# Layer 1 attention: the softmax weights turned in 32x32 blocks by VectorE and exchanged through DRAM, in place of TensorE's transposes

## The chip, the cores and the metric

The kernel runs on one core of one Trainium2 chip. The metric is the device time of one execution in microseconds, and a smaller one is better. Before the change it is 2187.76 us, the median of 3 runs (2186.99 to 2188.23).

## What is computed

Two post-norm transformer layers over x of shape (8, 256, 512), in float32. Layer 0 is an attention with 32 heads of 16 and a LoRA-expert projection; layer 1 is an attention with 32 query heads and 8 key/value heads of 128, and a feed-forward with GELU. The change touches layer 1's attention only:

```python
q = (x @ wq).reshape(B, T, 32, 128).transpose(0, 2, 1, 3)
k = (x @ wk).reshape(B, T, 8, 128).transpose(0, 2, 1, 3)
v = (x @ wv).reshape(B, T, 8, 128).transpose(0, 2, 1, 3)
q = q * cos + _rotate_half(q) * sin
k = k * cos + _rotate_half(k) * sin
scores = jnp.einsum('bhtd,bhsd->bhts', q, repeat(k)) / sqrt(128)
att = softmax(where(causal, scores, -inf))
out = jnp.einsum('bhts,bhsd->bhtd', att, repeat(v))
out = out.transpose(0, 2, 1, 3).reshape(B, T, 4096) @ wo
x = layernorm(x + out)
```

## The kernel before

Every engine has its program written out by hand in one block (`attention1`, lines 1380 to 1886), and semaphores alone tie the five programs together. The work is 64 steps: 8 groups g (one key/value head and its 4 query heads, weights loaded and split anew for each group) times 8 batches b. A step handles 256 tokens, in two tiles of 128. float32 products are made from halves: `product` (lines 22 to 26) multiplies high by high, high by low and low by high, so every operand has a high half (ScalarE's copy, fp32r) and a low half (a subtraction by VectorE or GpSimd).

TensorE's step n (`step`, line 1581) has, in this order: `scores(n-1)`, two transposes of the values, 4 products for the first query tile (bank SQ0) and 12 matmuls for the second (banks S0); `project(n)`, 72 matmuls for keys, values and queries; `turn(n-1)`, 12 transposes of the softmax weights p from SBUF into PSUM (lines 1530 to 1539); `rows(n-2)`, 24 matmuls with Wo; `values(n-1)`, 12 matmuls of the turned weights pT with V.

VectorE's step n (`step`, line 1799): `scored(n-1)` takes the low half of an earlier step's outputs (line 1712, two instructions, called outputs 0 and outputs 1 here; outputs 1 also waits for the last score products), the low half of V (line 1722), and 4 + 4 masked minima (line 1734); `keys(n)` rotates the keys (lines 47 to 49, 128x256); `normalised(n-1)` scales the weights (line 1745: 4 tiles of 128x128, the first query tile, and 4 of 128x256); `queries(n, 0)` and `queries(n, 1)` rotate the queries (lines 47 to 49, 128x512); `turned(n-1)` makes the low half of pT (line 1767, three); `accumulate(n-2)` adds two output tiles to Y (line 1773).

ScalarE's step n: outputs' high halves (line 1628), V's (line 1635), the 8 exponentials (line 1640), a copy of v (line 1646), the high halves of k (line 1650), of q (line 1654, two) and of pT (line 1661, three). At a group's start it splits Wk, Wv and Wq, and later Wo (line 1605). GpSimd's step n: adds the two parts of the rotated keys (line 1848) and takes their low half (line 1850), then the same for the queries in two halves (lines 1453 and 1455). At a group's start it takes low halves of the weights (line 1447), VectorE one of them.

SyncE issues the DMAs: x transposed for batches 2 to 7, Wo, and Y (lines 1458 to 1466) when layer 0's last stores are out, then the weights of each group.

The scores of step n+1 cannot begin before the queries of step n+1 are rotated by VectorE, added by GpSimd, copied by ScalarE and subtracted by GpSimd; that is the loop through all engines that the waits make.

## Time and profile before

| | |
|---|---|
| median of 3 runs | 2187.76 us (2186.99 to 2188.23) |
| the profiled execution's own time | 2187.78 us |
| its span | 2186.0 us |
| TensorE | 2129.5 us busy, 97% of the span |
| VectorE | 1502.5 us, 69% |
| ScalarE | 1067.4 us, 49% |
| GpSimd | 739.6 us, 34% |
| TensorE's mean granted clock | 0.991 |

The profile is of one execution of the program. Busy shares are over the whole span; a granted clock of 1.00 is the full speed. PE is TensorE's matmuls, PEld its weight loads, DVE VectorE, ACT ScalarE, POOL GpSimd, and SPq SyncE's queue of DMA issues. Layer 1's attention lies between about 541 and 1814 us of the span. Where an engine's instructions overlap in the listing, the distance from one start to the next tells how long each holds the engine.

### The profile page before, as it was taken

What the parts mean: (1) busy time and instruction counts of PE and PEld (TensorE: products, weight loads), DVE (VectorE), ACT (ScalarE), POOL (GpSimd) and SP (SyncE); (2) the same over time, 40 slices, a digit from 0 to 9 for tenths busy, and PEclk for the clock granted to TensorE, in tenths of its full rate; (3) what the DMA queues carried; (4) which work ended last, traced back from release to release, by engine and by line L of the source; (5) the groups of instructions that cost most, each with busy time, mean ns of one, the idle gap of its engine ahead of it and who ended that gap; (6) DMA issues with size and microseconds to landing.
All of it is one profiled execution on the core that took longest, in us unless ns stands there. A gap on an engine that the chain in (4) does not pass through costs nothing. (4 is left out here: it accounts for less than half of the span.)

```text
span 2186.0 us, 45039 instructions
## 1 busy us (share of the span) xinstructions
PE 2129.5 (97%) x14656; PEld 1868.8 (85%) x14656; DVE 1502.5 (69%) x4832; ACT 1067.4 (49%) x2791; POOL 739.6 (34%) x656
## 2 busy tenths in 40 slices
PE   7899999998999999999999999999999999999998
PEld 5677777766899999999999999999999997888886
DVE  5466666665777778777777777778787895333336
ACT  6888887883444434444445345444444443222222
POOL 5454454422323333324324324234233235110011
PEclk9999999999999999999999999999999999999999
DMA  2121101123500000000000001001000000100002
GB/s 92 40 69 49 48 10 38 39 78 114 229 0 20 30 0 19 29 0 19 29 0 19 29 0 47 1 0 48 0 0 19 0 0 30 30 22 26 19 19 77
DMA packets 19833, 73.06 MB, mean 33 GB/s; under 512 B 2624, under 2 KB 3136, under 8 KB 17600
## 3 DMA queue, kind: packets, MB, share of 16 engines
q1 hardware_dynamic: 19776, 72.36, 9.3%
q8 instruction: 28, 0.46, 0.1%
q14 instruction: 29, 0.24, 0.0%
HBM read 55.57 MB, written 16.78 MB: 33 GB/s over the span
## 5 line engine op out<-in xcount | busy, mean ns | idle before, releaser
L1640 ACT ACTIVATE kept_rows<-kept_rows,a_nmax 128x128 f32<-128x128 f32 (+1 forms) x512 | 227.4, 446 | 63.1 <-DVE a_nmax L1734 61.9
L986 DVE CUSTOM_DVE_ANT_0 kept_weights<-bank,kept_mask 128x256 f32<-128x256 f32 (+1 forms) x512 | 152.1, 353 | 126.7 <-issue 79.5
L1654 ACT ACTIVATE kept_turned_q<-kept_rows 128x256 fp32r<-128x256 f32 x126 | 52.8, 419 | 362.7 <-POOL kept_rows L1453 362.7
L1453 POOL TENSOR_TENSOR kept_rows<-kept_rows,kept_weights 128x512 f32<-128x512 f32 x126 | 163.6, 1298 | 190.4 <-DVE kept_weights L49 190.4
L1848 POOL TENSOR_TENSOR kept_weights<-kept_weights 128x256 f32<-128x256 f32 x63 | 46.6, 740 | 511.3 <-DVE kept_weights L49 511.3
L26 PE MATMUL bank<-a_XT_hi,kept_Wq_lo 128*128 (+1 forms) x768 | 214.4, 279 | 0.0
L25 PE MATMUL bank<-a_XT_lo,kept_Wq_hi 128*128 (+1 forms) x768 | 214.4, 279 | 0.0
L24 PE MATMUL bank<-a_XT_hi,kept_Wq_hi 128*128 (+1 forms) x768 | 214.4, 279 | 0.0
L24 PE MATMUL bank<-a_Wo_hi,kept_turned_q 128*128 128x512 f32 x512 | 206.8, 404 | 0.0
L25 PE MATMUL bank<-a_Wo_lo,kept_turned_q 128*128 128x512 f32 x512 | 201.2, 393 | 0.0
L26 PE MATMUL bank<-a_Wo_hi,a_o_lo 128*128 128x512 f32 x512 | 200.5, 392 | 0.0
L757 ACT ACTIVATE kept_weights<-kept_weights,l_nmax 128x256 f32<-128x256 f32 (+1 forms) x512 | 191.2, 454 | 10.0 <-DVE l_nmax L986 9.4
L1745 DVE TENSOR_SCALAR kept_rows<-kept_rows,a_rinv 128x128 f32<-128x128 f32 (+1 forms) x512 | 169.7, 392 | 4.5
L1712 DVE TENSOR_TENSOR a_o_lo<-bank,kept_turned_q 128x512 fp32r<-128x512 f32 x128 | 88.4, 691 | 94.0 <-ACT kept_turned_q L1628 82.6
L1734 DVE CUSTOM_DVE_ANT_0 kept_rows<-bank,kept_mask 128x128 f32<-128x128 f32 (+1 forms) x512 | 151.1, 352 | 0.0
L24 PEld LDWEIGHTS bank<-a_XT_hi,kept_Wq_hi 128*128 128x128 f32 x768 | 144.3, 188 | 0.0
L25 PEld LDWEIGHTS bank<-a_XT_lo,kept_Wq_hi 128*128 128x128 f32 x768 | 144.3, 188 | 0.0
L26 PEld LDWEIGHTS bank<-a_XT_hi,kept_Wq_lo 128*128 128x128 f32 x768 | 144.3, 188 | 0.0
L1628 ACT ACTIVATE kept_turned_q<-bank 128x512 fp32r<-128x512 f32 x128 | 69.1, 590 | 126.2 <-PE bank L26 126.2
L1767 DVE TENSOR_TENSOR a_pT_lo<-bank,a_pT_hi 128x512 fp32r<-128x512 f32 x192 | 120.7, 685 | 12.8 <-ACT a_pT_hi L1661 12.7
L24 PE MATMUL bank<-kept_turned_q 128*128 128x256 f32 (+1 forms) x384 | 128.2, 334 | 0.0
L26 PE MATMUL bank<-kept_turned_q 128*128 128x256 f32 (+1 forms) x384 | 122.1, 318 | 0.0
(352 smaller groups left out, 6612.9 us busy)
## 6 DMA issues: line engine op xcount, KB each, us to landing
kept_stage<-w_attn SPq DMA_DIRECT2D x7, 1536.0 KB, 6.1
kept_stage<-w_attn SPq DMA_DIRECT2D x8, 1024.0 KB, 4.8
kept_raw<-w_ffn SPq DMA_DIRECT2D x8, 513.0 KB, 3.5
kept_rows<-xT SPq DMA_DIRECT2D x8, 512.0 KB, 5.7
l_X<-x SPq DMA_DIRECT2D x8, 512.0 KB, 3.9
x<-l_X SPq DMA_DIRECT2D x16, 256.0 KB, 2.0
x2T_hi<-kept_stage SPq DMA_DIRECT2D x8, 512.0 KB, 4.3
x2T_lo<-kept_stage SPq DMA_DIRECT2D x8, 512.0 KB, 5.2
```

The source lines that it names most:

```text
L24: pe.matmul(out, w[0], x[0], start=first, stop=False)
L25: pe.matmul(out, w[0], x[1], start=False, stop=False)
L26: return pe.matmul(out, w[1], x[0], start=False, stop=last)
L757: act.activation(t, t, ACT.Exp, bias=nmax[:, st, j:j + 1], scale=-1.0).then_inc(exp_done, 1)
L986: dve.tensor_tensor_reduce(t, src, msk, -SCALE, BIG, ALU.add, ALU.min, nmax[:, st, j:j + 1]).then_inc(masked, 1)
L1453: eng.tensor_tensor(q32[:, hs, :], q32[:, hs, :], tmp[:, hs, :], ALU.add).then_inc(q_rot, 1)
L1628: act.activation(o[0][:, 2 * i:2 * i + 2, :], bank[:, Q0 + i, :].rearrange("p (h s) -> p h s", h=2), ACT.Copy).then_inc(o_hi, 1)
L1640: act.activation(t, t, ACT.Exp, bias=nmax[:, j:j + 1], scale=-1.0, accum_out=rsum[:, j:j + 1]).then_inc(exp_done, 1)
L1712: dve.tensor_tensor(dst, bank[:, Q0 + i, :].rearrange("p (h s) -> p h s", h=2), o[0][:, 2 * i:2 * i + 2, :].bitcast(F32), ALU.subtract).th ...
L1734: dve.tensor_tensor_reduce(t, src, msk, -SCALE, BIG, ALU.add, ALU.min, nmax[:, j:j + 1]).then_inc(masked, 1)
L1745: dve.tensor_scalar(t, t, rinv[:, half * HG + h:half * HG + h + 1], None, ALU.mult).then_inc(p_ready, 1)
L1767: dve.tensor_tensor(pT[1][:, c], bank[:, S0 + i, :], pT[0][:, c].bitcast(F32), ALU.subtract).then_inc(pT_lo, 1)
```

## The change

The softmax weights of all steps but the last are no longer transposed by TensorE. VectorE turns them in blocks of 32x32 inside SBUF (`blocks_turned`, three instructions, each over 128x512 numbers, into `blocks`). A DMA writes the 128x1536 result to DRAM (`p_blocks`), and four DMAs, one for each 32 partitions, read it back so that the blocks stand in transposed order (into the low half's buffer of pT). ScalarE copies the high half out of it (`blocks_high`, from SBUF), and VectorE subtracts in place (`blocks_low`, both operands in SBUF). The matmuls of `values` read pT with its blocks in another order.

Because of the way over DRAM, values are computed a step later: TensorE's step n has scores(n-1), project(n), rows(n-3), values(n-2). V gets two slots. The outputs and the accumulation follow, each a step later. The 4 scalings of the first query tile move from VectorE to ScalarE (`normalised`). The first-tile scores wait for `q_rot` and no longer for `q_lo`. SyncE's loads of x transposed for batches 3 to 7 and of Y come behind the first exchange, and the weights' loads behind an exchange in each group. `blocks` uses the space that the first feed-forward weights and b2 are loaded into at the end, so that load comes last. The last step keeps TensorE's transposes. The loops are unrolled by two.

```diff
@@ -1399,17 +1399,23 @@
         XT1 = turned_k[:].rearrange("p (a k t) -> p a k t", a=2, k=KT)
         Wo = pair("Wo", [P, HG, D])
         q32, q, tmp, k32, k = rotated_views(turned_q, rows_t, weights)
-        V = tuple(turned_q[:, i * S:(i + 1) * S].rearrange("p (t d) -> p t d", t=TT) for i in range(2))
+        V = (tuple(turned_q[:, i * S:(i + 1) * S].rearrange("p (t d) -> p t d", t=TT) for i in range(2)),
+             tuple(q[0][:, 2 * i:2 * i + 2, 0:P] for i in range(2)))
         p = rows_t[:, HG * S:HG * S + 3 * HG * P].rearrange("p (h t) -> p h t", h=HG)
         pT = pair("pT", [P, 3 * HG * P])
+        BL, NB = 32, 3 * HG
+        p_sent = blocks.rearrange("p (s c q) -> p c s q", s=P // BL, c=NB)
+        p_lines = p_blocks.rearrange("(a s) (b r) -> b s a r", s=BL, b=P // BL)
+        pT_by_block = tuple(t[:].rearrange("p (a c q) -> p c a q", a=P // BL, c=NB) for t in pT)
...
+        xt_in = {b: sem(f"xt_in{b}") for b in (2, 3)}
+        raw_in, p_out, pT_in = sem("raw_in"), sem("p_out"), sem("pT_in")
+        XT_LOADS = 32 * (B - 3) + 16
...
         @block.sync
         def _(sp):
-            for b in range(2, B):
-                sp.wait_ge(x2T_stored, 32 * (b + 1))
-                for half, src in zip(XT, (x2T_hi, x2T_lo)):
-                    sp.dma_start(half[:, b - 2].bitcast(F32), src[:, b]).then_inc(xt_in[min(b, 3)], 16)
-                if b == 2:
-                    sp.dma_start(raw[:, 0:QO], wa[:, 0, KV + QO:]).then_inc(raw_in, 16)
-                if b == 2:
-                    sp.dma_start(Y[:], x2).then_inc(y_in, 16)
-            sp.dma_start(raw1[:], w_ffn[:, 0, 0:raw1.shape[1]]).then_inc(ffn_in, 16)
-            sp.dma_start(b2[:], b2_row.partition_broadcast(P)).then_inc(ffn_in, 16)
-            with sp.Fori(1, G) as g:
+            def blocks_out(m):
+
+                sp.wait_ge(p_turned, 3 * m + 3)
+                if m > 0:
+                    sp.wait_ge(pT_in, 64 * m)
+                sp.dma_start(p_blocks, blocks).then_inc(p_out, 16)
+
+            def blocks_in(m):
+
+                sp.wait_ge(p_out, 16 * m + 16)
+                if m > 0:
+                    sp.wait_ge(o_done, 2 * m)
+                for i in range(P // BL):
+                    dst = pT[1][i * BL:(i + 1) * BL, :].bitcast(F32).rearrange("p (a r) -> p a r", a=P // BL)
+                    sp.dma_start(dst, p_lines[i]).then_inc(pT_in, 16)
+
...
+            load_xT(2)
+            sp.dma_start(raw[:, 0:QO], wa[:, 0, KV + QO:]).then_inc(raw_in, 16)
+            blocks_out(0)
+            blocks_in(0)
+            for b in range(3, B):
+                load_xT(b)
+            sp.dma_start(Y[:], x2).then_inc(xt_in[3], 16)
+            for m in range(1, STEPS - 1):
+                blocks_out(m)
+                blocks_in(m)
+                if m % B == 2 and m // B + 1 < G:
+                    load_qkv(m // B + 1)
+                if m % B == B - 1:
+                    load_wo(m // B + 1)
+            sp.dma_start(raw1[:], w_ffn[:, 0, 0:raw1.shape[1]]).then_inc(xt_in[3], 16)
+            sp.dma_start(b2[:], b2_row.partition_broadcast(P)).then_inc(xt_in[3], 16)
+            sp.wait_ge(xt_in[3], XT_LOADS + 32)
...
-                    if h % 2 == 0 and (not isinstance(n, int) or n >= 2):
-                        pe.wait_ge(o_lo, 2 * n - 3 + h // 2)
+                    if h % 2 == 0 and (not isinstance(n, int) or n >= 3):
+                        pe.wait_ge(o_lo, 2 * n - 5 + h // 2)
...
-                pe.wait_ge(k_lo, m + 1)
-                pe.wait_ge(q_lo, 2 * m + 2)
-                pe.wait_ge(pT_lo, 3 * m)
+                pe.wait_ge(k_rot, m + 1)
+                pe.wait_ge(q_rot, 2 * m + 2)
+                pe.wait_ge(masked, 8 * m)
                 for h in range(HG):
                     mm = pe.matmul(bank[:, SQ0, h * P:(h + 1) * P], q32[:, h, 0:P], k32[:, 0:P], start=True, stop=True)
                 mm.then_inc(s_done, 1)
+                pe.wait_ge(k_lo, m + 1)
+                pe.wait_ge(q_lo, 2 * m + 2)
...
-            def values(m, last=False):
...
                     pe.wait_ge(pT_lo, 3 * m + 1 + i)
-                    if not last:
-                        pe.wait_ge(q_parts, 2 * m + 3 + i)
-                    product(pe, bank[:, Q0 + i, :], halves(V, slice(None), 0), halves(pT, slice(None), slice(i * 512, i * 512 + 512)),
-                            True, False)
+                    if not isinstance(m, int) or m < STEPS - 2:
+                        pe.wait_ge(q_parts, 2 * m + 5 + i)
+                    if by_block:
+                        x = tuple(t[:, 4 * i:4 * i + 4] for t in pT_by_block)
+                        out = bank[:, Q0 + i, :].rearrange("p (c a q) -> p c a q", c=4, q=BL)
...
+                    product(pe, out, halves(v, slice(None), 0), x, True, False)
...
-            def step(n, b, g, g_rows):
+            def step(n, b, g, g_rows, odd):
                 if not isinstance(n, int) or n >= 2:
                     scores(n - 1)
                 project(n, b, g)
-                turn(n - 1)
+                if not isinstance(n, int) or n >= 3:
+                    rows(n - 3, g_rows)
                 if not isinstance(n, int) or n >= 2:
-                    rows(n - 2, g_rows)
-                values(n - 1)
-
-            step(1, 1, 0, 0)
+                    values(n - 2, odd)
+
+            step(1, 1, 0, 0, 1)
...
+            step(2, 2, 0, 0, 0)
+            pe.wait_ge(xt_in[3], XT_LOADS)
+            step(3, 3, 0, 0, 1)
+            with pe.Fori(2, B // 2) as i:
+                step(2 * i, 2 * i, 0, 0, 0)
+                step(2 * i + 1, 2 * i + 1, 0, 0, 1)
...
             scores(STEPS - 1)
+            rows(STEPS - 3, G - 1)
+            values(STEPS - 2, 0)
+            turn(STEPS - 1)
             rows(STEPS - 2, G - 1)
-            turn(STEPS - 1)
-            values(STEPS - 1, last=True)
+            values(STEPS - 1, 1, by_block=False)
...
+            def normalised(m):
+                act.wait_ge(rinv_done, 2 * m + 1)
+                for h in range(HG):
+                    t = p[:, h, 2 * P:3 * P]
+                    act.activation(t, t, ACT.Copy, scale=rinv[:, h:h + 1]).then_inc(p_ready, 1)
...
-            def turned(m):
+            def blocks_high(m):
+                act.wait_ge(pT_in, 64 * m + 64)
+                if not (isinstance(m, int) and m == 0):
+                    act.wait_ge(o_done, 2 * m)
                 for i in range(3):
-                    act.wait_ge(p_turned, 3 * m + 1 + i)
-                    if i == 0 and not (isinstance(m, int) and m == 0):
-                        act.wait_ge(o_done, 2 * m)
+                    c = slice(4 * i, 4 * i + 4)
+                    act.activation(pT_by_block[0][:, c], pT_by_block[1][:, c].bitcast(F32), ACT.Copy).then_inc(pT_hi, 1)
...
-            def step(n):
+            def step(n, odd):
+                if not isinstance(n, int) or n >= 3:
+                    outputs(n - 3)
+                softmax(n - 1, 1 - odd)
+                projected(n)
+                normalised(n - 1)
                 if not isinstance(n, int) or n >= 2:
-                    outputs(n - 2)
-                softmax(n - 1)
-                projected(n)
+                    blocks_high(n - 2)
                 keys(n)
-                if isinstance(n, int) and n == 1:
-                    turned(n - 1)
-                    queries(n, 0)
-                else:
-                    queries(n, 0)
-                    turned(n - 1)
+                queries(n, 0)
...
-            def normalised(m):
-                for half in range(2):
-                    c = slice(half * HG, half * HG + HG)
-                    dve.wait_ge(exp_done, 8 * m + 4 * half + 4)
-                    dve.reciprocal(rinv[:, c], rsum[:, c]).then_inc(rinv_done, 1)
-                    dve.wait_ge(rinv_done, 2 * m + half + 1)
+            def normalised(m, half):
+                c = slice(half * HG, half * HG + HG)
+                dve.wait_ge(exp_done, 8 * m + 4 * half + 4)
+                dve.reciprocal(rinv[:, c], rsum[:, c]).then_inc(rinv_done, 1)
+                dve.wait_ge(rinv_done, 2 * m + half + 1)
+                if half:
                     for h in range(HG):
-                        t = p[:, h, 0:2 * P] if half else p[:, h, 2 * P:3 * P]
-                        dve.tensor_scalar(t, t, rinv[:, half * HG + h:half * HG + h + 1], None, ALU.mult).then_inc(p_ready, 1)
...
+            def blocks_turned(m):
+
+                dve.wait_ge(p_ready, 8 * m + 8)
+                if not (isinstance(m, int) and m == 0):
+                    dve.wait_ge(p_out, 16 * m)
+                for c, keys_of in ((slice(0, 8, 2), slice(2 * P, 3 * P)), (slice(1, 8, 2), slice(0, P)), (slice(8, 12), slice(P, 2 * P))):
+                    dve.transpose(p_sent[:, c], p[:, :, keys_of].rearrange("p h (s q) -> p h s q", q=BL)).then_inc(p_turned, 1)
+
+            def blocks_low(m):
                 for i in range(3):
                     dve.wait_ge(pT_hi, 3 * m + 1 + i)
+                    c = slice(4 * i, 4 * i + 4)
+                    t = pT_by_block[1][:, c]
+                    dve.tensor_tensor(t, t.bitcast(F32), pT_by_block[0][:, c].bitcast(F32), ALU.subtract).then_inc(pT_lo, 1)
+
...
-            def step(n, b_rows, split=None, complete=None):
-                scored(n - 1, None if isinstance(n, int) and n < 2 else n - 2)
+            def step(n, odd, b_rows, split=None, complete=None):
+                scored(n - 1, 1 - odd, None if isinstance(n, int) and n < 3 else n - 3)
+                normalised(n - 1, 0)
                 keys(n)
-                normalised(n - 1)
+                normalised(n - 1, 1)
+                if not isinstance(n, int) or n >= 2:
+                    blocks_low(n - 2)
+                blocks_turned(n - 1)
                 queries(n, 0)
                 queries(n, 1)
                 if complete is not None:
                     statistics(complete)
-                turned(n - 1)
-                if not isinstance(n, int) or n >= 2:
-                    accumulate(n - 2, b_rows)
+                if not isinstance(n, int) or n >= 3:
+                    accumulate(n - 3, b_rows)
                 if split is not None:
                     split_wq(split)
```

**VectorE, one step of the loop, from the keys' rotation to the queries'.** kept_rows holds the weights p, kept_ffn_first the blocks. Before:

```order
L47 TENSOR_TENSOR kept_weights<-bank,kept_cos 128x256
L48 TENSOR_TENSOR kept_weights<-bank,kept_sin 64x256
L49 TENSOR_TENSOR kept_weights<-bank,kept_sin 64x256
L1741 RECIPROCAL a_rinv<-a_rsum 128x4
L1745 TENSOR_SCALAR kept_rows<-kept_rows,a_rinv 128x128 x4
L1741 RECIPROCAL a_rinv<-a_rsum 128x4
L1745 TENSOR_SCALAR kept_rows<-kept_rows,a_rinv 128x256 x4
L47 TENSOR_TENSOR kept_rows<-bank,kept_cos 128x512
```

Of the changed kernel, the same place:

```order
L1814 RECIPROCAL a_rinv<-a_rsum 128x4
L47 TENSOR_TENSOR kept_weights<-bank,kept_cos 128x256
L48 TENSOR_TENSOR kept_weights<-bank,kept_sin 64x256
L49 TENSOR_TENSOR kept_weights<-bank,kept_sin 64x256
L1814 RECIPROCAL a_rinv<-a_rsum 128x4
L1819 TENSOR_SCALAR kept_rows<-kept_rows,a_rinv 128x256 x4
L1850 TENSOR_TENSOR a_pT_lo<-a_pT_lo,a_pT_hi 128x4x4x32 x3
L1843 STREAM_TRANSPOSE kept_ffn_first<-kept_rows 128x4x4x32 x3
L47 TENSOR_TENSOR kept_rows<-bank,kept_cos 128x512
```

Between the keys and the queries stood 8 scalings; now there are 4 scalings, three subtractions that stood behind the queries (line 1767), and three block transposes.

**SyncE, the start of the attention.** Before:

```order
L1462 DMA a_XT_hi<-x2T_hi 128x1024
L1462 DMA a_XT_lo<-x2T_lo 128x1024
L1464 DMA kept_stage<-w_attn 128x2048
L1466 DMA kept_Y<-x 128x8192
L1462 DMA a_XT_hi<-x2T_hi 128x1024
L1462 DMA a_XT_lo<-x2T_lo 128x1024
```

Of the changed kernel:

```order
L1494 DMA a_XT_hi<-x2T_hi 128x1024
L1494 DMA a_XT_lo<-x2T_lo 128x1024
L1497 DMA kept_stage<-w_attn 128x2048
L1470 DMA p_blocks<-kept_ffn_first 128x1536
L1479 DMA a_pT_lo<-p_blocks 32x4x384 x4
L1494 DMA a_XT_hi<-x2T_hi 128x1024
L1494 DMA a_XT_lo<-x2T_lo 128x1024
```

The first exchange now stands ahead of the loads for batches 3 to 7 (ten of 512 KB) and of Y (4096 KB), and the second exchange behind them.

## Rows read from the trace of the kernel before

**Rows 1.** Stretches: PE, PEld, DVE, ACT, POOL busy us, granted clock, DMA share, GB/s
```profile
1398.71:1418.58 19.87, 19.87 (x144) 18.61 (x144) 15.44 (x44) 8.09 (x28) 5.51 (x6) 1.00 0.00 0
561.00:1793.00 1232.00, 1232.00 (x8794) 1153.59 (x8794) 976.27 (x2715) 532.78 (x1644) 422.15 (x406) 1.00 0.05 19
```
**Rows 2.** Timeline of TensorE in that step: start us, us, engine, line, what
```profile
1406.83 0.27 PE L1533 MATMUL bank<-kept_ident,kept_rows 128*128 128x128 f32 x1
...
1408.06 0.48 PE L24 MATMUL bank<-a_Wo_hi,kept_turned_q 128*128 128x512 f32 x1
...
1416.78 0.36 PE L24 MATMUL bank<-kept_turned_q 128*128 128x256 f32 x1
```
**Rows 3.** Timeline of VectorE in that step
```profile
1398.71 0.69 DVE L1712 TENSOR_TENSOR a_o_lo<-bank,kept_turned_q 128x512 fp32r<-128x512 f32 x1 [0.25 <-PE bank L26]
...
1403.65 0.18 DVE L1741 RECIPROCAL a_rinv<-a_rsum 128x4 f32<-128x4 f32 x1
...
1405.03 0.17 DVE L1741 RECIPROCAL a_rinv<-a_rsum 128x4 f32<-128x4 f32 x1
...
1406.57 0.68 DVE L47 TENSOR_TENSOR kept_rows<-bank,kept_cos 128x512 f32<-128x512 f32 x1
...
1411.00 1.89 DVE L1767 TENSOR_TENSOR a_pT_lo<-bank,a_pT_hi 128x512 fp32r<-128x512 f32 x3 [0.22 <-ACT a_pT_hi L1661]
1412.80 0.68 DVE L1773 TENSOR_TENSOR kept_Y<-bank,kept_Y 128x512 f32 x1
...
1418.58 0.69 DVE L1712 TENSOR_TENSOR a_o_lo<-bank,kept_turned_q 128x512 fp32r<-128x512 f32 x1 [0.25 <-PE bank L26]
```
**Rows 4.** Timeline of GpSimd, then of ScalarE, in that step
```profile
1403.70 0.74 POOL L1848 TENSOR_TENSOR kept_weights<-kept_weights 128x256 f32<-128x256 f32 x1 [9.76 <-DVE kept_weights L49]
1404.97 0.74 POOL L1850 TENSOR_TENSOR kept_turned_q<-kept_weights,kept_turned_q 128x256 fp32r<-128x256 f32 x1 [0.53 <-ACT kept_turned_q L1650]
...
1413.08 0.73 POOL L1455 TENSOR_TENSOR kept_turned_q<-kept_rows,kept_turned_q 128x256 fp32r<-128x256 f32 x1 [0.53 <-ACT kept_turned_q L1654]
...
1415.59 1.09 ACT L1628 ACTIVATE kept_turned_q<-bank 128x512 fp32r<-128x512 f32 x2 [2.58 <-PE bank L26]
```
**Rows 5.** Timeline of VectorE: first scaling of that step, and four in the last step
```profile
1403.87 0.65 DVE L1745 TENSOR_SCALAR kept_rows<-kept_rows,a_rinv 128x128 f32<-128x128 f32 x1
...
1798.62 0.88 DVE L1745 TENSOR_SCALAR kept_rows<-kept_rows,a_rinv 128x128 f32<-128x128 f32 x4
```
**Rows 6.** Timeline at a group's start: VectorE's and GpSimd's splits of the weights
```profile
1634.12 1.47 DVE L1447 TENSOR_TENSOR kept_Wq_lo<-kept_stage,kept_Wq_hi 128x1024 fp32r<-128x1024 f32 x1 [0.79 <-ACT kept_Wq_hi L1605]
...
1634.47 2.29 POOL L1447 TENSOR_TENSOR kept_Wv_lo<-kept_stage,kept_Wv_hi 128x512 fp32r<-128x512 f32 x1
```
**Rows 7.** VectorE's groups of instructions with both operands in SBUF, or one: busy us, mean ns
```profile
L1024 DVE TENSOR_SCALAR l_X<-l_X,l_mv,l_rstd 128x512 f32<-128x512 f32 x32 | 18.5, 579 | 4.0 <-POOL l_rstd L1237 4.0
...
L1204 DVE TENSOR_TENSOR l_xT_lo<-kept_rows,l_xT_hi 128x1024 fp32r<-128x1024 f32 x1 | 1.2, 1226 | 4.8 <-ACT l_xT_hi L724 4.8
```
**Rows 8.** DMA issues of the page: KB each, median us from issue to landing
```profile
kept_stage<-w_attn SPq DMA_DIRECT2D x7, 1536.0 KB, 6.1
```
**Rows 9.** Timeline of ScalarE: the splits at a group's start, Wo's split
```profile
1631.98 0.64 ACT L1605 ACTIVATE kept_Wk_hi<-kept_stage 128x512 fp32r<-128x512 f32 x1 [0.20 <-issue]
...
1634.94 1.06 ACT L1628 ACTIVATE kept_turned_q<-bank 128x512 fp32r<-128x512 f32 x2
...
1672.66 1.92 ACT L1605 ACTIVATE a_Wo_hi<-kept_stage 128x2048 fp32r<-128x2048 f32 x1 [1.28 <-PE bank L26]
```
**Rows 10.** DMA view between 530 and 600 us, in 40 slices of 1.75 us
```profile
GB/s 0 0 0 82 222 164 396 295 386 445 510 496 318 543 337 356 412 417 414 410 410 412 412 390 337 421 254 28 0 0 5 9 0 0 0 0 0 0 0 0
```
**Rows 11.** Timeline of VectorE in the last group: start of a batch's statistics, next work
```profile
1788.79 0.06 DVE L1777 MEMSET a_gates<- 128x1 f32 x1
...
1790.54 1.88 DVE L1767 TENSOR_TENSOR a_pT_lo<-bank,a_pT_hi 128x512 fp32r<-128x512 f32 x3
...
1793.53 1.00 DVE L1797 TENSOR_SCALAR kept_Y<-kept_Y,a_mv,a_rstd  x2
```

More of the change, by code:

```diff
@@ L1686, in _ @@
                 split_wo(g)
-                with act.Fori(2, B) as b:
-                    step(g * B + b)
+                step(g * B + 3, 1)
+                with act.Fori(2, B // 2) as i:
+                    step(g * B + 2 * i, 0)
+                    step(g * B + 2 * i + 1, 1)
+            outputs(STEPS - 3)
+            softmax(STEPS - 1, 1)
+            normalised(STEPS - 1)
+            blocks_high(STEPS - 2)
             outputs(STEPS - 2)
-            softmax(STEPS - 1)
-            act.wait_ge(ffn_in, 32)
+            turned_last()
@@ L1692, in _ @@
+            act.wait_ge(xt_in[3], XT_LOADS + 32)
             act.wait_ge(kv_done, STEPS - 1)
@@ L1830, in _ @@
-            scored(STEPS - 1, STEPS - 2)
-            normalised(STEPS - 1)
+            step(1, 1, None)
+            step(2, 0, None)
+            dve.wait_ge(xt_in[3], XT_LOADS)
+            step(3, 1, 0)
+            step(4, 0, 1)
+            step(5, 1, 2)
+            step(6, 0, 3)
+            step(7, 1, 4, split=1)
+            with dve.Fori(1, G - 1) as g:
+                step(g * B, 0, B - 3)
+                step(g * B + 1, 1, B - 2)
+                step(g * B + 2, 0, B - 1)
+                step(g * B + 3, 1, 0)
+                step(g * B + 4, 0, 1)
+                step(g * B + 5, 1, 2)
+                step(g * B + 6, 0, 3)
+                step(g * B + 7, 1, 4, split=g + 1)
@@ new lines, in _ @@
+            step((G - 1) * B, 0, B - 3)
+            step((G - 1) * B + 1, 1, B - 2)
+            step((G - 1) * B + 2, 0, B - 1)
+            step((G - 1) * B + 3, 1, 0)
+            for b in range(4, B):
+                step((G - 1) * B + b, b % 2, b - 3, complete=b - 4)
+                normalise(b - 4)
+            scored(STEPS - 1, 1, STEPS - 3)
+            normalised(STEPS - 1, 0)
+            normalised(STEPS - 1, 1)
+            blocks_low(STEPS - 2)
+            accumulate(STEPS - 3, B - 3)
@@ L1832, in _ @@
+            outputs(STEPS - 2, 0)
+            outputs(STEPS - 2, 1)
+            turned_last()
+            statistics(B - 4)
+            accumulate(STEPS - 2, B - 2)
+            normalise(B - 4)
             statistics(B - 3)
-            turned(STEPS - 1)
-            accumulate(STEPS - 2, B - 2)
             outputs(STEPS - 1, 0)
@@ L1870, in group @@
                 step(g * B + 1)
+                if not isinstance(g, int):
+                    step(g * B + 2)
                 split_wo(g)
-                with pool.Fori(2, B) as b:
+                with pool.Fori(2 if isinstance(g, int) else 3, B) as b:
                     step(g * B + b)
```

112 lines of the change are left out of this document (61 added, 51 removed).

## The prediction

> **What bounds the kernel now.** I read the stretches first, then each engine's timeline over one step, then the waits. TensorE has no gap in 1232 us of layer 1's attention, at a granted clock of 1.00, and a step takes 19.87 us [rows 1]. So a microsecond taken from TensorE's step is worth up to 61 us, the number of intervals between step 3 and the last. The other limit on a step is the loop of waits through all engines. I measure it from outputs 1 (1398.71 us), which waits for the last score products, to the next one (1418.58 us) [rows 3]. From there VectorE and ScalarE need 7.86 us until the queries' rotation starts at 1406.57 [rows 3]. From that start GpSimd's last subtraction starts 6.51 us later and ends after 7.24 us, at 1413.81 [rows 4]. The score products could then start, and outputs 1 comes 1.80 us after they do (1416.78 to 1418.58) [rows 2, 3]. With 0.05 us for the handover the loop is 7.86 + 7.24 + 0.05 + 1.80 = 16.95 us long. It has 2.92 us of slack against TensorE's 19.87, and this slack is what the change spends.
>
> **TensorE: what is removed.** The 12 transposes go from 1406.83 to 1408.06, 1.23 us a step [rows 2]. Without them TensorE's own work is 18.64 us a step. If nothing else bound, the gain would be 61 x 1.23 = 75 us.
>
> **VectorE: what is put ahead of the queries' rotation.** (a) The first tile's four scalings and their reciprocal leave the loop (the reciprocal now fills an idle stretch): 1403.65 to 1405.03, minus 1.38 us [rows 3]. (b) Three subtractions move from behind the rotation to ahead of it. They are held for 0.60 us each (three from 1411.00 to 1412.80) [rows 3]; now both operands lie in SBUF, and a 128x1024 one of that kind takes 1.23 us [rows 7], so half of it is 0.6 again. Plus 1.80. (c) Three block transposes of 128x512. No row shows one. One bound is a one-source instruction in SBUF of this size at 0.58 us [rows 7], some 0.45 from start to start; the other is 1.23 us, the row with twice the elements [rows 7]. I take 0.60, one element at a time like the nearest rows of 512. Plus 1.80.
>
> The Trainium skill speaks against (c): in "VectorE: DVE Perf Modes", under the three transpose paths, it gives 311 ns for a 128x128 bf16 transpose on VectorE and advises TensorE for a full 128x128 wherever PSUM will do as the destination. By its figure, estimated over 12 tiles, the transposes would take 3.7 us and the kernel 117 us more than in my sum.
>
> (d) VectorE and GpSimd hold each other up. The first scaling took 0.65 us in the step (1403.87), and it ended only after GpSimd's addition (1403.70 to 1404.44); four of them without GpSimd took 0.88 in all [rows 4, 5]. A subtraction with both operands in SBUF does it too: GpSimd's 128x512 one took 2.29 us beside VectorE's 1.47 us one [rows 6]. This agrees with the Trainium skill, "SBUF — State Buffer", on the two separate sides: VectorE and GpSimd share a pair of ports as an exclusive lock, held for a whole instruction. In the new order ScalarE reaches the keys' copy only after four scalings and three copies for pT, so GpSimd's subtraction for the keys (0.74 us [rows 4]) falls at about the start of VectorE's three. Either goes first; the other waits. Plus 0.74 us. The remaining scalings still wait for the keys' addition to end, plus 0.11 us.
>
> Together -1.38 + 1.80 + 1.80 + 0.74 + 0.11 = 3.07 us, more than the slack. The new loop is 16.95 + 3.07 = 20.02 us, and TensorE idles 1.4 us in each step. ScalarE's way gives the same: its last copy of q ends 0.1 us ahead of GpSimd's last subtraction, and the outputs' copies, V's, and VectorE's follow directly. **Steady steps: 61 x (20.02 - 19.87) = +9 us.**
>
> **What the slack used to absorb.** ScalarE's split of Wk, Wv and Wq lasts 2.96 us (1631.98 to 1634.94) and Wo's some 1.83 [rows 9]. Both stand ahead of the outputs' copies. Before, ScalarE idled 2.58 us there [rows 4]; now it comes straight from its last copy, so they lengthen the loop: 7 x 2.96 + 7 x 1.83 = **+34 us**. In the last group VectorE's statistics (1788.79 to 1790.54) and normalisation (1.00 us) [rows 11] stand ahead of the outputs: with two additions at 0.6 the engine is free some 1.0 us late, in four steps, **+4 us**.
>
> **The start.** The loads for batches 3 to 7 and Y, 9.4 MB, now wait for the first exchange; TensorE waits for all of them ahead of step 3, near 580 us. The first transposes end near 552 us, the way out and back takes some 10 us, and 9.4 MB at 410 GB/s [rows 10] take 23: they are there near 585. **+6 us.** **The end.** Rows and values come a step later, so one step's matmuls (24 and 12, 7.7 us) are left for the tail, and what step 2 saved was not on TensorE's account: **+6 us** after about 1 us of overlap.
>
> **The exchange itself** I cost at nothing in the loop. The way out (786 KB) is below the 6.1 us of 1536 KB [rows 8], and may take until TensorE's values, which the way back waits for in any case. Counted from outputs 1, those values end at about 16.65 us (the rotation's end, 10.94 + 4.2, and one and a half more), and ScalarE wants the weights at 20.02 + 4.4 (exponentials and v's copy 3.4, four scalings 0.25 each). That leaves the way back about 7.7 us, and 1.7 more until the loop is longer, as the subtractions wait for VectorE anyway; I expect 6, from the same row. If it takes X us above 9.4, each step takes X more. Values' matmuls with their blocks of 32 numbers have 0.5 us of cover; I keep their rate. The longer code is costed at nothing, as TensorE shows no gap at the loop's ends and turns [rows 1].
>
> **Sum:** 9 + 34 + 4 + 6 + 6 = 59. The profiled execution took 2187.78 us (span 2186.0), the median is 2187.76, so both give **2247 us**, 2.7% slower.
>
> **The rivals.**
> - *No collision.* GpSimd's subtraction slips in beside the transposes, which want one source only. Loop 19.28 us: 59 - 61 x 0.74 = +14, 2202 us. Against it: in (d) the engine that waited got its turn next.
> - *Faster: TensorE stays the bound.* The place is VectorE between keys and queries, the price is (b) + (c) + (d) = 4.34 us. The time is as before where this loop is 0.97 us shorter (59/61), a price of 3.37 us; from there down it is faster. With transposes at 0.15 and no collision (2.25 us) the loop is 17.93, under TensorE's 18.64; then -75 + 12, and of the 38 about 20 stay: 2145 us. For it: nothing shows a transpose's price, and overlaps that I do not see could shorten the loop. Against it: (b) alone is 1.80 on good rows.
> - *Transposes at half the rate*, 1.14 us from start to start: 61 x 1.62 = 99 more, 2346 us.
> - *The exchange is late* by, say, 1 us: 2308 us. Four DMAs of 32 partitions in pieces of 1.5 KB are shown by no row.
> - *It does not do what it says*: the order shows the transposes gone from all steps but the last, so I leave it 1%.
>
> **Chances.** My forecast, 2225 to 2275, 0.48; no collision 0.15; faster 0.22; transposes slow 0.07; exchange late 0.07; the last 0.01. A measurement of this kernel tells from no change what exceeds about 0.2%, 4.4 us. Faster 0.22, within 0.03, slower 0.75. The range leaves out the slow transposes and the best of the faster cases: 2150 to 2310. The slower cases alone hold 2195 to 2310.
>
> **What the changed profile would show.** Loop steps of 20.0 us, TensorE with three gaps in each (in values, ahead of the first-tile scores, ahead of the products), 93% busy; three STREAM_TRANSPOSE at 0.6 apart; one of the three subtractions, or GpSimd's for the keys, drawn out by up to 0.74; steps of about 23 us at each group's start and 21.8 at Wo's split; a wait for loads ahead of step 3. The prediction is wrong if TensorE is without gaps in the loop, or if ScalarE waits for the four DMAs in each step.

## The result, and the profile after

The changed kernel takes **2239.21 us** (median of 4 runs, 2237.78 to 2239.59) against 2187.38 us (4 runs, 2186.65 to 2188.23) before, on the same chip: a ratio of 1.0236, 95% interval 1.0218 to 1.0253. It is 2.4% slower. The span grew by 51.3 us, from 2186.0.

The page of the changed kernel, its span, part 1 and the queues of part 3:
```profile
span 2237.3 us, 43374 instructions
...
PE 2106.2 (94%) x13900; PEld 1809.0 (81%) x13900; DVE 1536.4 (69%) x4765; ACT 1135.6 (51%) x3047; POOL 844.2 (38%) x656
...
q14 instruction: 100, 0.82, 0.1%
q8 instruction: 33, 0.54, 0.1%
```
Stretches of it (columns as in [rows 1]): one ordinary step, the stretch that had no gap before, and 19 us around a group's start.
```profile
1408.28:1427.53 19.25, 18.96 (x129) 17.00 (x129) 15.99 (x45) 9.19 (x31) 9.43 (x7) 1.00 0.22 67
561.00:1793.00 1232.00, 1164.20 (x7770) 1055.63 (x7770) 968.09 (x2538) 580.69 (x1833) 512.92 (x390) 0.97 0.32 99
838.00:847.00 9.00, 5.60 (x36) 4.56 (x34) 2.53 (x5) 3.32 (x6) 4.11 (x6) 1.00 0.39 90
847.00:857.00 10.00, 5.89 (x27) 5.92 (x28) 5.01 (x21) 5.84 (x22) 4.52 (x3) 0.50 0.01 2
```
An ordinary step got *shorter*: 19.25 us where it was 19.87 [rows 1]. In the same 1232 us, though, TensorE is now idle for 68. The last two lines show where: around a group's start it is idle for 7.5 of 19 us, and over the second of them the granted clock is 0.50 (1.2 GHz).

VectorE's timeline over that ordinary step (start us, us, engine, line, what, idle before it), then GpSimd's and ScalarE's rows that belong to it. L1819 are the second tile's scalings, L1850 the three subtractions, L1843 the block transposes, L47 the start of a rotation.
```profile
1408.28 0.69 DVE L1786 TENSOR_TENSOR a_o_lo<-bank,kept_turned_q 128x512 fp32r<-128x512 f32 x1
...
1413.43 1.51 DVE L1819 TENSOR_SCALAR kept_rows<-kept_rows,a_rinv 128x256 f32<-128x256 f32 x4
1414.86 1.88 DVE L1850 TENSOR_TENSOR a_pT_lo<-a_pT_lo,a_pT_hi 128x512 fp32r<-128x512 f32 x3
1416.67 1.89 DVE L1843 STREAM_TRANSPOSE kept_ffn_first<-kept_rows 128x512 f32<-128x512 f32 x3
1418.48 0.65 DVE L47 TENSOR_TENSOR kept_rows<-bank,kept_cos 128x512 f32<-128x512 f32 x1
...
1427.53 0.69 DVE L1786 TENSOR_TENSOR a_o_lo<-bank,kept_turned_q 128x512 fp32r<-128x512 f32 x1
```
```profile
1414.81 2.54 POOL L1956 TENSOR_TENSOR kept_turned_q<-kept_weights,kept_turned_q 128x256 fp32r<-128x256 f32 x1 [0.81 <-ACT kept_turned_q L1711]
...
1424.94 0.73 POOL L1461 TENSOR_TENSOR kept_turned_q<-kept_rows,kept_turned_q 128x256 fp32r<-128x256 f32 x1 [0.53 <-ACT kept_turned_q L1715]
```
```profile
1412.76 1.67 ACT L1723 ACTIVATE a_pT_hi<-a_pT_lo 128x512 fp32r<-128x512 f32 x3
1414.32 0.41 ACT L1711 ACTIVATE kept_turned_q<-kept_weights 128x256 fp32r<-128x256 f32 x1
```
The three transposes stand 0.60 us apart, and the loop reads as the prediction built it: 10.20 us from outputs 1 to the rotation, before 7.86, and 9.05 from there to the next outputs 1. But VectorE's three subtractions take 1.81 us, as three without a collision. GpSimd's keys' subtraction takes 2.54 us instead of 0.74 [rows 4]: it follows ScalarE's copy at 1414.32, it alone waits, and for all three of them; its own 0.73 us, up to 1417.35, then lie beside the first block transpose, and the three transposes keep their 0.60 us. Nothing waits for it in turn, since TensorE's products, the readers, need GpSimd's last subtraction for the queries as well, which ends at 1425.67.

A group's start: ScalarE, VectorE and TensorE.
```profile
844.51 0.63 ACT L1660 ACTIVATE kept_Wk_hi<-kept_stage 128x512 fp32r<-128x512 f32 x1 [3.42 <-issue]
```
```profile
849.95 0.69 DVE L1786 TENSOR_TENSOR a_o_lo<-bank,kept_turned_q 128x512 fp32r<-128x512 f32 x1 [1.86 <-issue]
```
```profile
851.11 0.55 PE L24 MATMUL bank<-kept_early,kept_Wk_hi 128*128 128x256 f32 x1 [7.40 <-DVE kept_turned_q L1796]
```
"issue" is time in which the engine waits for nothing that the profile shows. Ahead of the Wk split ScalarE stands so for 3.42 us, where before it was 0.20 us [rows 9]. Here the loop over the groups jumps back to the start of its body. Its body is longer than before: six steps of code on ScalarE where it was three, and eight on VectorE, whose steps stand all written out, where it was four. The word "issue" alone proves nothing, since it can also stand for a wait whose releaser was not found: with the loop over the groups written out (below), the keys' rotation still has it in all 63 steps (90.0 us in all). So the jump needed an experiment.

To weigh the places against each other I took the starts of VectorE's subtraction of V's low half (L1796, L1722 before), one in each of 64 steps, and sorted the 63 intervals. The kernel before has 19.91 us on average in all of them.

| intervals | mean us | over before, in all | predicted, in all |
|---|---|---|---|
| the first 3 (loads behind the exchange) | 21.85 | +5.8 | +6 |
| 7 with a group's start | 26.2 | +44.1 | +22 |
| 7 just behind those | 20.6 | +4.6 | +1 |
| 7 with Wo's split | 21.0 | +7.8 | +14 |
| 35 others | 19.25 | -23.2 | +5 |
| the last 4 (statistics) | 20.7 | +3.2 | +5 |
| after the last such instruction | 400.1 (390.9) | +9.1 | +6 |

With -0.2 us ahead of the first of them this is, but for rounding, the +51.3 of the span (predicted +59). Two lines are far off, with opposite signs. Of the starts, the first (22.1 us) is entered without a jump back, five are 26.9 to 27.4, and the last, which VectorE enters without a jump, 25.7.

### The profile page after: what moved, and what is told of

The parts are those of the page before. It is cut to its first block and busy times, and to the rows that moved or that the text cites. A ratio compares the mean times of both kernels' runs of the same rounds, so it can differ in the third digit from the quotient of the medians.

```text
span 2237.3 us, 43374 instructions
## 1 busy us (share of the span) xinstructions
PE 2106.2 (94%) x13900; PEld 1809.0 (81%) x13900; DVE 1536.4 (69%) x4765; ACT 1135.6 (51%) x3047; POOL 844.2 (38%) x656
## 5 line engine op out<-in xcount | busy, mean ns | idle before, releaser
L24 PE MATMUL bank<-a_Wo_hi,kept_turned_q 128*128 128x512 f32 x512 | 201.8, 394 | 1.0 <-DVE a_o_lo L1786 0.9
L1956 POOL TENSOR_TENSOR kept_turned_q<-kept_weights,kept_turned_q 128x256 fp32r<-128x256 f32 x63 | 156.4, 2483 | 52.2 <-ACT kept_turned_q L1711 52.2
L2165 ACT ACTIVATE f_h<-bank,f_b 128x512 f32<-128x512 f32 x64 | 43.2, 687 | 156.0 <-PE bank L26 149.0
L1850 DVE TENSOR_TENSOR a_pT_lo<-a_pT_lo,a_pT_hi 128x512 fp32r<-128x512 f32 x189 | 118.7, 680 | 0.3 <-ACT a_pT_hi L1723 0.3
```

Source lines behind the costliest of these rows:

```text
L24: pe.matmul(out, w[0], x[0], start=first, stop=False)
L1850: dve.tensor_tensor(t, t.bitcast(F32), pT_by_block[0][:, c].bitcast(F32), ALU.subtract).then_inc(pT_lo, 1)
L1956: pool.tensor_tensor(k[1], k32, k[0].bitcast(F32), ALU.subtract).then_inc(k_lo, 1)
```

## The experiments

All ran beside runs of the kernel before, whose median was 2187.4, 2187.2 and 2186.5 us in the three sets.

**Control: ScalarE scales the first tile, in the kernel before.** VectorE's four scalings go to ScalarE there, and nothing else.
```
+act.activation(t, t, ACT.Copy, scale=rinv[:, h:h + 1]).then_inc(p_ready, 1)
```


> The kernel before with one part of the change alone: ScalarE scales the first query tile's weights in place of VectorE. Theory (TensorE binds the kernel before, and its transposes have 2.9 us of slack): no change, 2186 to 2190 us. Rival (ScalarE's 1.2 us delay the keys' copy and the transposes): above 2192 us.

2187.74 us, ratio 1.000 (0.999 to 1.001). From outputs 1 to the queries' rotation it is 6.57 us there instead of 7.86. Where TensorE is the bound, 1.3 us taken from the loop of waits is worth nothing.

**One more transpose.** A fourth, of 128x256, ahead of the three in each step.
```
+dve.transpose(extra[:].rearrange("p (s c q) -> p c s q", s=P // BL, c=2),
+              p[:, 0:2, P:2 * P].rearrange("p h (s q) -> p h s q", q=BL))
```


> The changed kernel with one more block transpose of 128x256 on VectorE in each step, ahead of the three, into a scratch tile nobody reads. Theory (VectorE between keys and queries is in the loop): an instruction of 256 columns holds VectorE about 0.33 us, each steady step becomes 19.55 us, and the whole 2257 to 2262 us. Rival (VectorE has room there, something else sets the step): 2239 us, no change.

2259.99 us, 20.8 more, ratio 1.0338 (1.032 to 1.0355). Ordinary steps are 0.32 us longer, 63 x 0.32 = 20. The extra transpose stands 0.36 us ahead of the next one, and the three behind it are 0.04 us shorter in all. So VectorE's time between keys and queries sets the length of a step, microsecond for microsecond.

**Rotation first.** The queries' rotation goes ahead of the subtractions and transposes.
```
 normalised(n - 1, 1)
+queries(n, 0); queries(n, 1)
 blocks_low(n - 2); blocks_turned(n - 1)
-queries(n, 0); queries(n, 1)
```


> VectorE rotates the queries first and makes the three subtractions and the three block transposes behind them; nothing else differs from the changed kernel. Theory (the loop of waits from outputs 1 to outputs 1 binds, 19.25 us in the changed kernel's trace, because six VectorE instructions stand in it): 3.6 us leave the loop, TensorE's 18.64 us bind, steady steps fall to 18.6 to 18.8 us, Wo's split is absorbed, and the whole takes 2160 to 2185 us. Rival (the exchange through DRAM is what costs, by its time or its traffic): it starts 4.2 us later in the step, so the time stays at 2239 or rises.

2195.43 us, ratio 1.0034 (1.0020 to 1.0048), 43.8 less than the change, but 10 above the end of the expected range. Ordinary steps are 18.8 to 19.05 us, near TensorE's 18.64 of work, and Wo's split is absorbed again. Most group starts come to 22.8 to 23.2. Two new costs: the second interval is 32.75 us, for TensorE waits 12.9 us for the loads behind a first exchange that now starts later; and ScalarE waits for the exchange in 52 steps.
```profile
ACT a_pT_hi L1723 <- DMA a_pT_lo<-p_blocks: 78.2, 52, 3.3
```
VectorE's three subtractions now meet GpSimd's work on the queries. Here the two engines take turns: GpSimd's subtraction comes in behind VectorE's first, and its addition behind VectorE's second.
```profile
1406.18 3.55 DVE L1850 TENSOR_TENSOR a_pT_lo<-a_pT_lo,a_pT_hi 128x512 fp32r<-128x512 f32 x3
```
```profile
1406.22 1.24 POOL L1461 TENSOR_TENSOR kept_turned_q<-kept_rows,kept_turned_q 128x256 fp32r<-128x256 f32 x1 [0.53 <-ACT kept_turned_q L1715]
1407.43 1.75 POOL L1459 TENSOR_TENSOR kept_rows<-kept_rows,kept_weights 128x512 f32<-128x512 f32 x1
1409.71 0.73 POOL L1461 TENSOR_TENSOR kept_turned_q<-kept_rows,kept_turned_q 128x256 fp32r<-128x256 f32 x1 [0.53 <-ACT kept_turned_q L1715]
```
VectorE's three take 3.55 us instead of 1.88 (0.69, 1.23 and 1.79 us each). The last row lies beside the first block transpose, and neither is drawn out.

**No exchange.** Both sets of DMAs are left out, and the halves are taken straight from VectorE's blocks, so the weights that enter the values' products are not in their places.
```
-sp.dma_start(p_blocks, blocks)
-sp.dma_start(dst, p_lines[i])   (four)
+act.activation(pT_by_block[0][:, c], p_sent[:, c], ACT.Copy)
```


> The changed kernel without the five exchange DMAs of a step: ScalarE and VectorE take the halves of pT straight from the blocks that VectorE turned, so each block stays in the partitions where it was made and the weights are not those of the reference. Theory A (at a group's start the engines' next piece of program comes late because its DMA queues behind the exchange): the steps at a group's start fall from 27.0 to about 22.2 us, ScalarE's wait before the split of Wk from 3.4 to 0.2 us, and the whole to 2195 to 2210 us. Theory B (the jump back over a longer body costs that by itself): group starts stay at 27 us and the whole at 2233 to 2239. Steady steps stay at 19.2 us by both.

2242.35 us, ratio 1.0256 (1.0239 to 1.0273), 3 above theory B's range. The first three intervals lose 5.8 us in all, so the exchange is what delays the start. The starts behind a jump are 0.1 to 1.2 us shorter (26.3 at the first of them, and ScalarE's issue wait there is 2.42 us). The other steps are 0.2 us *longer*. The edit makes VectorE wait for its own subtractions ahead of the transposes, and they start 1.99 us behind the first subtraction instead of 1.81. That accounts for the 0.2 us, so the DMAs cost a step nothing, and most of the issue wait stays without them.

**Subtractions and transposes in turn.**
```
-blocks_low(n - 2)
-blocks_turned(n - 1)
+for i, (c1, keys_of) in enumerate(...):
+    dve.tensor_tensor(t, t.bitcast(F32), pT_by_block[0][:, 4 * i:4 * i + 4].bitcast(F32), ALU.subtract)
+    dve.transpose(p_sent[:, c1], p[:, :, keys_of].rearrange("p h (s q) -> p h s q", q=BL))
```


> The changed kernel with VectorE's three subtractions and three block transposes in turn (subtraction, transpose, subtraction, transpose, ...) instead of three and then three. It puts a question on GpSimd's subtraction of the keys' low half, which lasted 2.5 us instead of 0.74 us, as long as VectorE's three subtractions stood back to back. Theory (an instruction of VectorE with two SBUF inputs keeps GpSimd out, and the next one that is queued gets in first): with a transpose of one input in between GpSimd gets in there, and its instruction lasts at most 1.4 us. Rival (the transpose keeps it out as well): it lasts 3.1 us or more, until all six are done. Time 2235 to 2245 us under both, since GpSimd's instruction ends ahead of its readers.

2276.78 us in one run, some 37 more than the change; the time that I expected is missed, the statement on GpSimd holds. VectorE's rows, then GpSimd's:
```profile
1415.47 1.51 DVE L1819 TENSOR_SCALAR kept_rows<-kept_rows,a_rinv 128x256 f32<-128x256 f32 x4
1417.18 0.96 DVE L1861 TENSOR_TENSOR a_pT_lo<-a_pT_lo,a_pT_hi 128x512 fp32r<-128x512 f32 x1 [0.19 <-DVE kept_rows L1819]
1418.06 0.70 DVE L1862 STREAM_TRANSPOSE kept_ffn_first<-kept_rows 128x512 f32<-128x512 f32 x1
```
```profile
1416.86 0.73 POOL L1966 TENSOR_TENSOR kept_turned_q<-kept_weights,kept_turned_q 128x256 fp32r<-128x256 f32 x1 [0.81 <-ACT kept_turned_q L1711]
```
The edit put the wait for the scalings' own end (0.19 us) ahead of the first subtraction. GpSimd got in first, took its plain 0.73 us, and VectorE's first subtraction lasted 0.96 instead of 0.65. Together that is 0.5 us a step, as the intervals show (19.7 to 20.1), and 63 x 0.5 = 32. So the collision of the prediction is real, and it can fall on VectorE. In both kernels GpSimd's row begins 0.12 to 0.13 us before the scalings end; what differs is that VectorE then pauses here, and goes straight on in the change. Since GpSimd got in ahead of the first subtraction, this run does not show what a transpose in between would have done, which was its question.

**The loads spread over the start**, on top of the rotation first.
```
 load_xT(2)
...
+load_xT(3)
 blocks_out(0); blocks_in(0)
-for b in range(3, B): load_xT(b)
+for b in range(4, B): load_xT(b)
+blocks_out(1); blocks_in(1)
 sp.dma_start(Y[:], x2)
```


> The kernel with the rotation first, and the loads of x transposed spread around the first two exchanges: block 3 ahead of the first exchange, blocks 4 to 7 between the first and the second, Y behind the second, and VectorE waits for Y only ahead of its first accumulation. With the rotation first alone the second interval of the loop was 32.75 us instead of about 19, so 12 us of its 2195.4 us lay at the start. Theory (the loads stood behind an exchange that came late): the intervals 1 to 4 come to at most 22 us each, and the time to about 2183 us (2180 to 2187), 0.2% under the kernel before. Rival (the start is limited by the transfers' own 6 MB at the rate that the memory gives): the interval only moves to the next steps, and the time stays at 2195. The intervals at the groups' starts (22.8 to 23.1 us) don't change under either.

2179.45 us, ratio 0.9965 (0.9953 to 0.9977), a little below the expected 2180 to 2187, and the first version under the kernel before. The second interval falls from 32.75 to 20.99.

**The group loop written out**, in the changed kernel, on TensorE, ScalarE and VectorE.
```
-with pe.Fori(1, G) as g:        (act too; dve: 1, G - 1)
+for g in range(1, G):
```


> The changed kernel with the loop over the groups written out on TensorE, ScalarE and VectorE (the same instructions in the same order, no jump back over a long body; the short inner loops stay). Theory (the jump back to a body that is twice as long stops ScalarE for 3.4 us and VectorE for 1.9 us before a program piece is there): the six group starts that now take 26.9 to 27.4 us come down to about 22, as the first one at 22.1 which is entered without a jump, so about 5 x 6 = 30 us less: 2209 us (2203 to 2216), and the idle time without a releaser ahead of the Wk split goes. Rival (the pieces of a straight program come as late as those behind a jump, since the inner loops jump too): group starts stay at 26 to 27 us and the time at 2239. A third way (the collision of the weights' transfer of 1536 KB with the exchange): also no change.

2196.49 us, ratio 1.0043 (1.0028 to 1.0058): 42.7 less than the change, more than the 30 expected and outside the range. The group starts give 28.7 of it, as expected, the intervals behind them 7.7, and the rest is spread. Without the jumps' cost the change is still 9 us slower than the kernel before. The starts are 22.05 to 22.4 us, as the one that is entered without a jump, and the intervals behind them 19.0 to 20.1. ScalarE has no issue wait there any more. VectorE's split and TensorE's first matmul at the same start as above:
```profile
841.11 1.48 DVE L1453 TENSOR_TENSOR kept_Wq_lo<-kept_stage,kept_Wq_hi 128x1024 fp32r<-128x1024 f32 x1 [2.92 <-ACT kept_Wq_hi L1660]
```
```profile
843.96 0.36 PE L24 MATMUL bank<-kept_early,kept_Wk_hi 128*128 128x256 f32 x1 [2.26 <-DVE kept_turned_q L1796]
```
TensorE waits 2.26 us instead of 7.40, and the granted clock behind that stays 1.00:
```profile
843.00:848.00 5.00, 4.04 (x34) 4.07 (x35) 3.56 (x20) 4.20 (x19) 3.08 (x2) 1.00 0.05 10
848.00:853.00 5.00, 5.00 (x42) 4.93 (x42) 4.83 (x12) 3.03 (x8) 2.64 (x2) 1.00 0.01 3
```

**The same, on one engine at a time.**

> The changed kernel with the group loop written out on ScalarE alone. Which engine's jump costs the 42.7 us? Theory: ScalarE's, whose 3.4 us stand ahead of the Wk split at each start; everything else at the start waits for it: 2239 - 6 x 5 = 2209 us (2203 to 2215), and VectorE's 1.9 us stay hidden behind it. Rival: VectorE's jump, 1.86 us ahead of the outputs' low half, and TensorE's own waits count the same, so ScalarE's alone gives 2225 or more.

> The changed kernel with the group loop written out on VectorE alone. Theory (ScalarE's jump is what costs): at most 6 x 1.5 = 9 us less, 2230 to 2240. Rival (VectorE, with eight steps in its loop's body, is the one that is late): 2205 to 2215, and ScalarE's alone gives little.

ScalarE alone: 2224.05 us, ratio 1.0167 (1.0152 to 1.0183), 15.2 less than the change. VectorE alone: 2227.73 us, 1.0185 (1.0170 to 1.0201), 11.5 less and in neither of its two ranges. My theory that ScalarE's jump was the whole of it falls. Each run shows the other engine's wait in full; VectorE with ScalarE written out, then ScalarE with VectorE written out:
```profile
847.46 0.69 DVE L1786 TENSOR_TENSOR a_o_lo<-bank,kept_turned_q 128x512 fp32r<-128x512 f32 x1 [3.00 <-issue]
```
```profile
844.75 0.63 ACT L1660 ACTIVATE kept_Wk_hi<-kept_stage 128x512 fp32r<-128x512 f32 x1 [3.80 <-issue]
```
The two waits overlap, so taking one away leaves the other: starts of 24.9 and 25.9 us where both together give 22.05. The two add up to 26.7 of 42.7 us; the other 16 come only with both gone. TensorE was written out in that run as well, but its own jump can be read here: at the last group's start of the run with ScalarE alone, VectorE's code is straight too and only TensorE still jumps. That start is 22.19 us and the interval behind it 19.03, where all three written out give 22.06 and 19.04. So TensorE's jump costs about 0.1 us, and the 16 us are the overlap of the other two.

**Control: the kernel before, written out.**

> The kernel before with the same loops over the groups written out. A control: are the 42.7 us that this gives in the changed kernel something that the kernel before could have had as well, or are they the change's own cost? Theory (the body there is shorter, ScalarE waits 0.2 us a jump and TensorE covers it): no change, 2185 to 2189 us. Rival (the jumps cost the kernel before as well, in TensorE's queue): up to 10 us less.

2189.50 us, ratio 1.001 (1.000 to 1.0019), just above the expected 2189, intervals of 19.87 as before. The jump costs the kernel before nothing; the 42.7 us are the change's own.

**All together, twice.** Rotation first, loads spread and the loop written out; in the first version ScalarE's high halves of the blocks also come behind the keys' copy.

> All three together, and one more: rotation first, loads spread at the start, the group loop written out, and ScalarE's high halves of the blocks behind the keys' instead of ahead of them (with the rotation first ScalarE waited 1.5 us a step for the exchange there). Theory: steps at 18.8 us, where TensorE with 18.64 us of work is the bound, group starts at 20 to 22 us, no late start: 2187 - 63 x 1.0 + about 40 for the starts and the ends = 2150 to 2166 us, 1 to 1.7% under the kernel before. Rival (group starts are set by the clock that falls or by the splits themselves, not by the program's pieces): about 2180.

> Rotation first, the loads spread over the start, and the group loop written out on TensorE, ScalarE and VectorE; ScalarE's order as in the change (the blocks' high halves ahead of the keys'). The version of 2174.5 us had them behind the keys', and GpSimd's subtraction of the keys' low half then ran against VectorE's scalings (2.00 instead of 1.51 us), so that its steps were 19.20 us. Theory: steps stay at 18.93 us as in the kernel with spread loads; there the six starts behind a jump were 22.7 to 23.3 us with 19.7 to 20.4 us behind them, and written out they come to about 20.4 and 19.0: 6 x (2.6 + 0.9) = 21 us less than its 2179.5, so 2158 us (2154 to 2166), 1.3% under the kernel before. Rival (written out, ScalarE's late exchange spoils a start as much as the jump did): 2170 to 2180.

The first takes 2174.48 us, ratio 0.9946 (0.9932 to 0.9959), and misses its range; the second **2146.89 us, 0.9816 (0.9803 to 0.9830)**, 11 below what I expected and 7 below the range. The two differ only in ScalarE's order. In the first the steps are 19.20 us, and GpSimd's keys' subtraction comes early enough to run into VectorE's scalings: four take 2.00 us in 58 of its steps, where they take 1.51 in nearly all steps of the second. VectorE, then GpSimd, in the first:
```profile
1436.68 2.00 DVE L1822 TENSOR_SCALAR kept_rows<-kept_rows,a_rinv 128x256 f32<-128x256 f32 x4
```
```profile
1437.78 0.75 POOL L1960 TENSOR_TENSOR kept_turned_q<-kept_weights,kept_turned_q 128x256 fp32r<-128x256 f32 x1 [0.53 <-ACT kept_turned_q L1714]
```
In the second version TensorE works nearly through, at 1.00; the ordinary steps average 18.72 us, and all 63 intervals 19.1, with starts (20.0) and the last four (21.4 to 22.5) in them:
```profile
561.00:1740.00 1179.00, 1159.60 (x8004) 1073.75 (x8003) 1073.27 (x2622) 605.25 (x1886) 471.38 (x404) 1.00 0.35 106
```

## Why the prediction was right, and where only in sum

The forecast of 2247 us is 8 us above the measured time, and the side is right. Its terms are not all: the ordinary steps were forecast too long and the group starts too short, by 28 and 22 us in the table above, and that these offset each other is luck.

- **The loop of waits as the bound** was right. The rotation's start moved by 2.34 us where (a), (b), (c) and the 0.11 of (d) give 2.33; the extra transpose showed that each microsecond there counts in every step, and the rotation first that it counts only there.
- **(b) and (c)** were right in size: 1.81 us for each three. The figure that the Trainium skill gives in "VectorE: DVE Perf Modes", under the three transpose paths, would have made the transposes 3.7 us by estimate; the trace shows 1.81 for the same data in blocks of 32, so the estimate does not hold for this form.
- **(d), the collision, failed.** The step said that either goes first, the other waits, and that 0.74 us are added. GpSimd was the one that waited, off the path, so the loop was 19.25 us, which is the rival without a collision (19.28). Its mechanism was nearly right too: GpSimd's own 0.73 us do lie beside the first transpose, but only after it was held for all three subtractions. Its 2202 us failed on the jumps, which no rival had. I put the price of a collision on the path without asking which of the two stands there. That made the steady steps 61 x 0.77 = 47 us too long, and it rules the other terms too, since all intervals were built on 20.02.
- **"The longer code is costed at nothing, as TensorE shows no gap at the loop's ends and turns" failed.** TensorE could show no gap while the step had 2.92 us of slack; the row that mattered was ScalarE's "0.20 <-issue" [rows 9], which the prediction shows and uses nowhere, and even that row does not tell that a longer body would make it 3.4. Written out, the loop over the groups gave back 42.7 us. The split's own term held: the one start without a jump is 22.14 - 19.25 = 2.9 us over an ordinary step, predicted 2.96. Behind a jump it is 7.6 to 8.2 on both engines.
- **Wo's split, the statistics, the start and the end** were right or near: Wo's 1.8 us over an ordinary step as predicted, the last group 1.45 a step where 1.0 was taken, the start +5.8 for +6, the end +9.1 for +6.
- **The exchange at nothing in the loop** was right: without it no step is shorter. It does cost the 6 us at the start, and about 1 us at a group's start.
- **TensorE's three gaps and 93% busy** were right for the stretch (1164 of 1232 us, 94%), wrong for a step, where 18.96 of 19.25 us are busy. Most of the gaps lay at the starts, so the share agrees by chance.
- **The rival "faster"** did not happen: it needed transposes at 0.15 us, and they take 0.60. What holds is its limit: with the work between keys and queries gone from the loop, ordinary steps come to 18.72 us, by TensorE's 18.64. That version takes 2147 us where the rival gave 2145, but by an order that the change does not have, so the two numbers agree by chance.

## What to carry to other kernels

Before a bound engine's work is cut, ask what the slack behind it has been hiding: here splits and jumps that had cost nothing became +6 us on average at seven places, while the steps themselves got shorter. Look at the idle time "issue" of *every* engine at a loop's turn, not only the bound one's. Put a collision between two engines on the path only after asking which of the two waits, and whether somebody waits for it. Code that feeds a later step (here the subtractions and transposes) belongs behind the work that the next step waits for.

## What the hardware showed that I had not expected

- **The same three subtractions of VectorE treated GpSimd in three ways.** In the changed kernel GpSimd's keys' subtraction, 0.05 us ahead of VectorE's first by the trace's starts, lasted until all three were through, while VectorE's lost nothing; mean over all steps:
```profile
L1956 POOL TENSOR_TENSOR kept_turned_q<-kept_weights,kept_turned_q 128x256 fp32r<-128x256 f32 x63 | 156.4, 2483 | 52.2 <-ACT kept_turned_q L1711 52.2
```
  With a pause of 0.19 us ahead of VectorE's first, GpSimd had its 0.73 us and VectorE waited. With the rotation first, GpSimd came 0.04 us behind the start of VectorE's first, and the two took turns, instruction by instruction. The turns and the run with the pause agree with the rule of the Trainium skill, "SBUF — State Buffer", on the two separate sides (an exclusive lock on a shared pair of ports, held for a whole instruction). That GpSimd is held over three instructions in the changed kernel goes beyond it, and no run here shows why.
- **A block transpose does not collide with GpSimd's subtraction**: in the rotation-first run both keep their plain 0.73 us and 0.60 from start to start, side by side. Four scalings with one tensor from SBUF do collide (2.00 instead of 1.51 us).
- **A jump back over a longer body costs 3.4 us of ScalarE and up to 3.0 of VectorE**, 0.2 on ScalarE before, and about 0.1 us a start on TensorE. The packets on the instruction queues grew from 57 to 133, and I take it that the next piece of the program is fetched late. That is not shown; only the jump's part in it is: a straight program has 137 packets and no such wait. About 1 of the 3.4 us goes with the exchange (2.4 to 2.7 without it).
- **TensorE's clock.** In the 7.40 us of idle time the granted clock fell to 0.50 (1.2 GHz), and the first 5.89 us of work behind it ran at that; around 2.26 us of idle time it stayed at 1.00 (2.4 GHz). So a long wait at a group's start is paid for again in slower work behind it: the first matmul of the step lasts 0.55 us there and 0.36 in the version written out.
- A wait of VectorE for its own last instructions, directly behind them, cost 0.19 us a step with subtractions and transposes in turn and 0.18 without the exchange (some 12 us over 63 steps).
